# Emitting the first LayerNorm statistics of block b+2 ahead of the second LayerNorm of block b

## The diff under test

`phase_A(b + 2)` is its two parts, `ln_stats` and `ln_apply`, one behind the other. The change emits `ln_stats(b + 2, 1, ...)` between `phase_D(b)` and `phase_E1(b)`; `ln_apply(b + 2, 1, ...)` stays behind `phase_E1(b)`. No operation is added or removed. It acts in turns 0 to 5.

```diff
     for b in range(NB):
         phase_D(b)
+        if b + 2 < NB:
+            ln_stats(b + 2, 1, "A%d" % (b + 2))
         phase_E1(b)
         if b + 2 < NB:
-            phase_A(b + 2)
+            ln_apply(b + 2, 1, "A%d" % (b + 2))
         if b + 1 < NB:
             vq[b + 1] = phase_hoist_kvq_mm(b + 1)
         phase_E2xr(b)
```

## What the kernel has to compute

```python
def _L0_attn_ref(x, gamma, wq, wk, wv, wa, wg, wo):
    x = _rmsnorm(x, gamma)
    q = x @ wq; k = x @ wk; v = x @ wv
    a = jax.nn.sigmoid(x @ wa)
    g = x @ wg
    y = _gate_loop_operator(k * v, q, a)     # h_t = a_t h_(t-1) + kv_t ; y = q h
    return (y * jax.nn.silu(g)) @ wo

def _L0_ffn_ref(x, W_r, W_k, W_v, mu_r, mu_k):
    x_prev = jnp.concatenate([0, x[:, :-1]], axis=1)
    xr = mu_r * x + (1.0 - mu_r) * x_prev
    xk = mu_k * x + (1.0 - mu_k) * x_prev
    r = jax.nn.sigmoid(xr @ W_r.T)
    k_act = jnp.square(jax.nn.relu(xk @ W_k.T))
    return r * (k_act @ W_v.T)

x = x + _L0_attn_ref(_layernorm(x), ...)
x = x + _L0_ffn_ref(_layernorm(x), ...)
```

## The kernel as it stood

| what | value |
|---|---|
| time, median of 2 runs | 844.16 us (843.79 to 844.53) |
| profiled execution: its own time, its span | 848.48 us, 846.9 us |
| TensorE, VectorE, ScalarE busy | 68%, 39%, 29% of the span |
| chain that ended last | PE 42%, DVE 23%, ACT 12%, DMA 7% |
| TensorE idle ahead of the `W_wkT` product, ended by VectorE L414 | 48.1 us in all |
| TensorE idle ahead of the `W_wrT` product, mostly ended by VectorE L474 | 48.0 us in all |

### Its profile

One profiled execution on the slowest core, in us unless ns is written; L12 is line 12 of the kernel. 1 busy time (PEld: TensorE's weight loads), 2 busy tenths in 40 slices (PEclk: granted clock), 3 DMA queues, 4 the chain that ended last, 5 costly groups with the idle time before them and its releaser, 6 DMA issues.

```text
span 846.9 us, 12771 instructions; the slowest of 8 cores (838.9 to 846.9 us)
## 1 busy us (share of the span) xinstructions
PE 574.0 (68%) x4864; PEld 496.0 (59%) x4864; DVE 334.1 (39%) x602; ACT 248.2 (29%) x378; POOL 5.1 (1%) x13
## 2 busy tenths in 40 slices
PE   0000006798779877987798869976997699679075
PEld 0000005687669766976688659865986589558064
DVE  0002711332743283427342744274427442635232
ACT  2000003126241623162416141624162415041421
POOL 2000000000000000000000000000000000000000
PEclk9999999989889998999899889998999899889578
DMA  9999992001101310131003100220031001001101
GB/s 171 184 185 166 164 170 43 13 2 26 26 1 42 84 26 1 37 89 26 1 13 102 38 1 12 103 38 1 4 110 38 1 2 63 13 1 51 25 1 50
DMA packets 40203, 44.94 MB, mean 53 GB/s; under 512 B 34768, under 2 KB 34896, under 8 KB 38992
## 3 DMA queue, kind: packets, MB, share of 16 engines
q0 software_dynamic: 1296, 18.87, 13.4%
q1 hardware_dynamic: 38848, 25.25, 11.2%
HBM read 46.22 MB, written 8.39 MB: 64 GB/s over the span
## 4 chain that ended last, share of the span: by engine, by line
PE 42%; DVE 23%; ACT 12%; another core or an unknown queue 7%; DMA 7%; issue 7%; DVEq 1%; ACTq 0%; SPq 0%; POOLq 0%
PE pp L194 39%; DVE fC L404 6%; DVE y2b L474 3%; DVE xh_fm L484 3%; PE pp L209 3%; DMA xhat_fm<-stg 3%; DMA W_wk<-wk 3%; ACT bfP L252 2%; ACT bfP L247 2%; DVE fC L469 2%; DVE fB L395 2%; ACT bfP L455 2%; ACT stg L247 2%; DMA xh_fm<-bfP 1%
## 5 line engine op out<-in xcount | busy, mean ns | idle before, releaser
L194 PE MATMUL pp<-xhat_fm,W_wk 128*128 128x256 bf16 x512 | 59.9, 280 | 134.0 <-DMA xhat_fm<-stg 134.0
L194 PEld LDWEIGHTS pp<-xhat_fm,W_wk 128*128 128x128 bf16 x512 | 51.3, 100 | 141.2 <-issue 134.0
L194 PE MATMUL pp<-xh_fm,W_wkT 128*128 128x256 bf16 x512 | 73.3, 316 | 48.1 <-DVE fC L414 48.1
L194 PEld LDWEIGHTS pp<-xh_fm,W_wkT 128*128 128x128 bf16 x512 | 57.2, 113 | 64.0 <-issue 49.9
L194 PE MATMUL pp<-y2b,W_wrT 128*128 128x256 bf16 x512 | 61.5, 284 | 48.0 <-DVE y2b L474 27.4
L194 PE MATMUL pp<-xhat_fm,W_wq 128*128 128x256 bf16 x512 | 68.2, 303 | 28.5 <-ACT fB L386 28.5
L194 PEld LDWEIGHTS pp<-y2b,W_wrT 128*128 128x128 bf16 x512 | 51.6, 102 | 57.9 <-issue 50.0
L194 PEld LDWEIGHTS pp<-xhat_fm,W_wq 128*128 128x128 bf16 x512 | 55.3, 109 | 41.1 <-issue 30.0
L224 DVE TENSOR_TENSOR x_tm<-x_tm,pp 128x512 f32<-128x512 f32 x64 | 42.6, 686 | 57.5 <-PE pp L209 55.2
L194 PE MATMUL pp<-xhat_fm,W_wg 128*128 128x256 bf16 x512 | 59.9, 280 | 4.4 <-DVE fC L414 4.4
L194 PE MATMUL pp<-xh_fm,W_wvT 128*128 128x256 bf16 x512 | 58.5, 276 | 3.0 <-ACT xh_fm L504 3.0
(11 more groups left out here) (64 smaller groups left out, 552.9 us busy)
## 6 DMA issues: line engine op xcount, KB each, us to landing
x_tm<-x SPq DMA_DIRECT2D x16, 512.0 KB, 5.4
out<-x_tm SPq DMA_DIRECT2D x8, 1024.0 KB, 4.0
W_wk<-wk POOLq DMA_DIRECT2D x1, 2048.0 KB, 21.6
W_wv<-wv POOLq DMA_DIRECT2D x1, 2048.0 KB, 35.3
W_wa<-wa POOLq DMA_DIRECT2D x1, 2048.0 KB, 48.6
W_wq<-wq POOLq DMA_DIRECT2D x1, 2048.0 KB, 63.3
W_wg<-wg POOLq DMA_DIRECT2D x1, 2048.0 KB, 75.5
W_wo<-wo POOLq DMA_DIRECT2D x1, 2048.0 KB, 87.7
```

The source lines that it names most:

```text
L194: nc.tensor.matmul(pj[:, h * 256:(h + 1) * 256], wview(wname, kc, douc * 128, (douc + 1) * 128), rhs_fn(kc), start=st, stop=sp)),
```

## A guess before measuring

A serial chain from second LayerNorm through transposes, shift copy, VectorE mixes and scan was taken to bound each turn; 844.2 us plus 31.5 us (turns 1 to 5) and 3 us (turn 0) gave 878.7 us, predicted as 878, range 862 to 890.

## On the chip

The edit cost 3.9% of the run time.

| | kernel before | kernel after |
|---|---|---|
| time, median | 847.01 us (10 runs, 843.79 to 849.82) | 879.8 us (12 runs) |
| ratio | | 1.0393 (95% interval 1.037 to 1.0417) |
| profiled execution: own time, span | 848.48 us, 846.9 us | 879.09 us, 877.6 us |
| spans of the 8 cores | 838.9 to 846.9 us | 870.5 to 877.6 us |
| one turn, turns 1 to 5 (mean distance of the starts of the `W_wkT` product) | 85.08 us | 91.35 us |

The kernel became 3.9% slower, about 33 us. The median of before was 844.16 in its first two runs and 847.01 over all ten. The runs of the changed kernel took 877.77 to 884.07 us, but for one of 895.38 us, in which one half of the chip ran at a lower granted clock and which the ratio leaves out.

What follows compares the result with a forecast made beforehand.

Steps and rivals of the forecast that it cites:

- forecast growth of 34.5 us: Whole loop: 31.5 us more over turns 1 to 5 plus 3 us more in turn 0.
- the base of 844.2 us: Time of the kernel before, to which the prediction added 34.5 us to reach 878.7 us.
- A delay of the shift copy of `xh_fm` delays the turn by as much.: Residual add to next `W_wkT` product: one serial chain, TensorE waiting at its end; copy L455 6.3 us later, turn likewise.
- The transposes, 6.5 us, were wholly hidden and become visible.: After the second LayerNorm: two transposes, about 6.5 us, hidden behind the statistics before; afterwards they delay the copy to about 475.7.
- x of block b+2 is not there yet.: Start of the moved statistics: x lands 4.6 to 5.5 us after issue, so passes start near 452.0, not 448.7.
- The table load moves, and is not added.: ScalarE, second LayerNorm: it saves its 1.28 us table load; the statistics' table load with the root takes 1.5 us.
- The sum: 6.3 us in each of turns 1 to 5, 3 us in turn 0.: Turns 0 to 5: 31.5 us over turns 1 to 5; turn 0 has x already, so 3 us remain.
- The strongest way to another end,: x landed when ScalarE comes free, transposes overlap within 4.4 us: 0.8 us lost a turn, about 849 us; within 2% chance 0.12.
- A lower clock would hide under VectorE.: TensorE after longer idling: a lower granted clock could add a little, most of it hidden under the VectorE chain.

## Review

### Why the prediction was right

The prediction was 878 us; the kernel took 879.8 us. The main cause is as it said: the statistics of block b+2 had run on ScalarE while the second LayerNorm's transposes were in flight, nearly for nothing, and now run in front of that LayerNorm, on the chain, where they also wait for their x. With the statistics left out of the loop the kernel took 838.7 us and a turn 83.54 us, against 85.08 us in the kernel before and 91.35 us after: the same work costs 1.5 us a turn in its old place and 7.8 us in its new one, 4.3 us for itself and 3.5 us for the wait. The 4.3 us are less than the 6.4 us of work because ScalarE had been idle for 1.86 us ahead of the second LayerNorm, which the statistics now fill.

That the time was met within 2 us is in part luck. The forecast growth of 34.5 us was 1.7 us above the measured 32.8 us, and the base of 844.2 us was 2.8 us below the 847.0 us of all ten runs; the two errors lie against each other, and 847.0 + 34.5 would have been 881.5 us. Point by point:

- **A delay of the shift copy of `xh_fm` delays the turn by as much.** Held. Over turns 1 to 5 the copy came 27.12 us after the last copy L441 of its turn had ended, and 20.82 us before: 6.3 us later, in turns that grew by 6.27 us. From the copy to the `W_wkT` product it took 24.37 us before and 24.35 us after.
- **The transposes, 6.5 us, were wholly hidden and become visible.** Held. From where ScalarE is done with the second LayerNorm to the copy it is now 6.67 us (484.11 to 490.78), of which the copies L386 cover 2 us and 4.65 us are ScalarE idle. Leaving out one of the two transposes changed the turns of the kernel before not at all (85.08 and 85.07 us) and made those of the changed kernel 3.1 us shorter.
- **x of block b+2 is not there yet.** Held. The passes were forecast to start 3.3 us after ScalarE came free; they did so 2.6 to 4.3 us after it, 15.7 us in five turns. With statistics of an x that was already loaded, the changed kernel took 864.2 us, 15.6 us less, and a turn was 3.5 us shorter. The wait has its root in the store of block b-1, which took 4.69 us in the turn read and behind which the load is issued. Note how the wait holds up the second LayerNorm too: ScalarE takes its instructions in program order, so the second LayerNorm, whose first pass could start 1.86 us after the last copy L441 in the kernel before, stood behind the pass that waited for x. The Trainium skill says the same, in "PSUM — Partial Sum Buffer", section "Engine vs sequencer instructions": the queues of ScalarE and VectorE are strictly first in, first out. The trace agrees: the passes on `bfP` start only at 474.90, after the square root of block b+2.
- **The table load moves, and is not added.** Held. The load of the activation table, 1.28 us, stands ahead of the square root of b+2 now, and none ahead of the second LayerNorm's. The Trainium skill, "ScalarE: Activation LUTs", section "What ACT_TABLE_LOAD costs", gives 1283 ns for the load, which the trace shows, and adds a drain of about 1380 ns to each switch; in this trace the root starts 1.30 us after the load does, so no such time lies between the load and the root. ScalarE was idle for 1.43 us ahead of the load, so the trace does not show what a drain ahead of it would cost a busy ScalarE.
- **The sum: 6.3 us in each of turns 1 to 5, 3 us in turn 0.** Held. Turns 1 to 5 grew by 6.27 us each. In turn 0 the stretch from the start of the `W_wo` product to that of the `W_wkT` product grew by 2.7 us, on all eight cores (52.8 to 52.9 us before, 55.5 to 55.6 us after). What the sum left out is turns 6 and 7, which hold no statistics: they came out 1.2 us shorter together in the mean of the cores, and no run shows why.
- **The strongest way to another end,** x already there and transposes that overlap, about 849 us. It did not come: x was not there, and the second transpose was issued 3.2 us after the first and landed 3.1 us after that. Even with x there the kernel took 864 us; the transposes did not overlap, and leaving one of the two out made a turn of the changed kernel 3.1 us shorter.
- **A lower clock would hide under VectorE.** Held. In the last 29 to 30 us ahead of the `W_wkT` product the granted clock was 0.78 of full speed after and 0.91 before, means between its two levels of 1.2 and 2.4 GHz, and a product on `W_wrT` took up to 9.97 us instead of 7.15. But the `W_wkT` product starts 14.21 us after the `W_wrT` product in both kernels (477.76 to 491.97 before, 500.91 to 515.12 after on the same core), and both times it waited for VectorE (L414), behind the mixes and the scan.

### What to carry to other kernels

An operation whose result is not needed for long is best placed behind the last operation that feeds a slow transfer, where its engine would only wait. There it costs only what it sticks out beyond the transfer (here 1.5 us of 6.4 us of work). Moved ahead of the chain it lengthens the chain by its own time, less the idle that it fills there (here 4.3 us, with 1.86 us of idle filled), and its engine then waits idle for the transfer that the operation used to cover. Before an operation is moved earlier in an in-order queue, look at when its own input lands: if that is later than the queue comes free, all that stands behind it waits too. The test is cheap: leave the operation out once and see how much the turn shortens (here 1.5 us for 6.4 us of work).

### What was not expected of the hardware

A product of 64 matmuls on `W_wrT` took 8.5 to 10.0 us in every turn of the changed kernel, against 7.15 us in turns 0 to 5 of the kernel before, and in turns 0 to 5 TensorE had waited 6.0 to 9.1 us ahead of it instead of 1.3 to 2.8 us. In the last two turns of the kernel before, where it had waited 7.2 and 27.4 us, the same product took 8.8 and 9.8 us. The `W_wq` product ahead of it took about as long in both kernels (8.5 to 10.0 us in turns 0 to 5). TensorE's busy time rose from 574.0 to 586.5 us for the same 4864 matmuls. None of it shows in the length of a turn: from the shift copy to the `W_wkT` product, a stretch that holds the slower product, it took 24.37 us before and 24.35 us after. It shows where nothing covers it: with one `xh_fm` transpose left out of the changed kernel, the last product of the slowest core took 10.01 us at a granted clock of 0.70 instead of 7.15 us, and from the start of the last `W_wkT` product to the end that core took 28.4 us, against 25.7 us on core 2 of the same run, where the product took 7.15 us.

**TensorE on core 7, kernel before, then kernel after** (timeline: start us, us, instruction [idle before <-releaser]).
```profile
477.76 7.15 PE L194 MATMUL pp<-y2b,W_wrT 128*128 128x256 bf16 x64 [2.52 <-DVE fB L395]
491.97 9.62 PE L194 MATMUL pp<-xh_fm,W_wkT 128*128 128x256 bf16 x64 [7.06 <-DVE fC L414]
```
```profile
500.91 8.85 PE L194 MATMUL pp<-y2b,W_wrT 128*128 128x256 bf16 x64 [5.99 <-DVE fB L395]
515.12 8.58 PE L194 MATMUL pp<-xh_fm,W_wkT 128*128 128x256 bf16 x64 [5.36 <-DVE fC L414]
```

**TensorE on the slowest core (0), changed kernel with one `xh_fm` transpose left out, its last product on `W_wvT`.**
```profile
838.96 10.01 PE L194 MATMUL pp<-xh_fm,W_wvT 128*128 128x256 bf16 x64 [3.01 <-ACT xh_fm L504]
```
